# Graph attention over 4096 nodes: adjacency units of 128 rows by half the columns, and high masks before low masks at the ends of a superstep

### What does this kernel compute?

```python
h = maximum(layernorm(x), 0)                 # x: 4096 x 128 float32
H = h @ W_w.T + W_b
e = (H @ a_src)[:, None] + (H @ a_dst)[None, :] + a_b
e = where(adj == 0, -inf, e)                 # adj: 4096 x 4096 int32 (64 MB)
e = where(e >= 0, e, 0.2 * e)
out = x + softmax(e, axis=1) @ H
```

### Which lines change?

A unit becomes 128 rows (32 of each of the four row quarters of the superstep) by half of the columns of each quarter: four units cover steps 0 to 3 of a superstep, the other four cover steps 4 to 7. Its contiguous piece in memory is 2 KB, before it was 4 KB; a unit stays 1 MB. Each unit is transposed by one instruction, before by two. Units are turned five ahead of the step, before eight. VectorE converts two units of the first superstep, before four. The first and the last step of a superstep do their 16 high matmuls first, then their 16 low ones, and high banks are given free by ScalarE's eviction alone.

```diff
 # constants and views
-    DVE_HALVES = (0, 2, 4, 7)
+    DVE_HALVES = (0, 2)
+    LEAD_UNITS = 5
-    AHEAD = 16 + DIVIDE + RING
-    FULL = C - -(-AHEAD // 8)
+    AHEAD = 8 + DIVIDE + LEAD_UNITS + RING
     ADDED, STORED = AHEAD + 2, AHEAD + 3
+    FULL = C - -(-STORED // 8)
-    adj_q = adj.rearrange("(h i c a k) (q j) -> c k h q a i j", h=2, i=2, c=C, a=B, k=K, q=Q)
+    adj_q = adj.rearrange("(i c a k) (q e j) -> c e k q a i j", i=Q, c=C, a=B, k=K, q=Q, e=2)
-        raw = sb("raw", [P, RING, 2, 1024], i32)
+        raw = sb("raw", [P, RING, Q, 512], i32)
 # SyncE (GpSimd alike, for the other two column quarters)
-            def load(h, c, k, pair, home=raw, landed=raw_in):
-                    sp.dma_start(home[B * q:B * q + B, h % RING], adj_q[c, k, pair, q]).then_inc(landed[h % RING], 16)
+            def load(u, ss, e, k, home=raw, landed=raw_in):
+                    sp.dma_start(home[B * q:B * q + B, u % RING], adj_q[ss, e, k, q]).then_inc(landed[u % RING], 16)
 # ScalarE: prologue
+            spread_s(3)
+            spread_s(4)
-            signs_of(0, 0, 0, BUILD_SIGNS[0])
-            spread_s(3)
-            signs_of(1, 1, 0, BUILD_SIGNS[1])
-            spread_s(4)
-            convert(5)
+            signs_of(0, 0, 0, ACT_SIGNS[0])
+            convert(4)
...
-            convert(6)
 # ScalarE: loop
                 def bytes_of(m, r):
+                    u = r + LEAD_UNITS
...
-                    act.wait_ge(halves_turned, 8 * m + (r + 5))
+                    act.wait_ge(halves_turned, 8 * m + (u - RING + 1))
                 def evict(m):
                     for k in range(K):
-                        if k < K - 1:
-                            act.wait_ge(group_done, 3 * m + (k + 1))
-                        else:
-                            act.wait_ge(steps_used, 8 * m + (8 + RING))
+                        act.wait_ge(hi_done, 4 * m + (k + 1))
...
                 for r in range(LEAD, LEAD + 8):
-                    step(C - 2, r, turn=r < 8)
+                    step(C - 2, r)
 # VectorE
-            def turn(parity, r):
-                for i in range(2):
-                    last = V.transpose(at_v[:, parity, r // 2, 2 * (r % 2) + i],
-                                       adj8[:, r % RING, 1024 * i:1024 * i + 1024].bitcast(u32)
-                                       .rearrange("p (c b) -> p c b", c=C))
-                last.then_inc(halves_turned, 1)
+            def turn(parity, u):
+                V.transpose(at_v[:, parity, u // K, u % K],
+                            adj8[:, u % RING, :].bitcast(u32).rearrange("p (i c b) -> p i c b", i=Q, c=K)
+                            ).then_inc(halves_turned, 1)
...
             products(0)
-            turn_first(5)
-            products(1)
-            turn_first(6)
-            tables_lo(0)
-            convert(7)
-            turn_first(7)
-            dve.wait_ge(halves_turned, 8)
+            dve.wait_ge(halves_turned, K)
             masks_of(0, 1, AT[:, 0, 0, :])
+            turn_first(4)
...
                 def turn_next(m, parity, r):
-                    if r == 8:
-                        dve.wait_ge(masks_ready, 8 * m + 8)
-                    dve.wait_ge(raw_converted, 8 * m + (r + 9 - OF_DVE))
-                    turn((parity + r // 8 + 1) % 2, r % 8)
+                    u = r + LEAD_UNITS
+                    if u % K == 0 and not (isinstance(m, int) and m == 0):
+                        dve.wait_ge(masks_ready, 8 * m + (u - 12))
+                    dve.wait_ge(raw_converted, 8 * m + (u + 1 - OF_DVE))
+                    turn((parity + u // 8) % 2, u % 8)
...
                     for k in range(K):
-                        dve.wait_ge(ga_ready, 4 * m + (k + 1))
+                        dve.wait_ge(ga_ready, 4 * m + (k + 5))
+                        if k < K - 1:
+                            dve.wait_ge(lo_done, 3 * m + (k + 1))
+                        else:
+                            dve.wait_ge(steps_used, 8 * m + (8 + RING))
...
-                    if c == 0:
-                        dve.wait_ge(halves_turned, 8 * ss + 8)
+                    if c % K == 0:
+                        dve.wait_ge(halves_turned, 8 * ss + (c + K))
...
                 dve.wait_ge(AC_ready, 1)
+                tables_lo(0)
+                products(1)
                 products(2)
 # TensorE
+                def edge_step(ss, c):
+                    masks = masks_for(ss, c)
...
+                    for part, free, done in ((0, ga_ready, hi_done), (1, banks_free, lo_done)):
+                        for g in range(K):
+                            if c == 0:
+                                pe.wait_ge(free, 4 * ss + (g + 1))
+                                pe.sem_inc(pe_gate, 1)
+                            for k in range(K):
+                                last = T.matmul(ps[:, 4 * part + g, 0:2 * PAD], masks[part][:, k, P * g:P * g + P],
+                                                tables[:, K * c + k, part], start=c == 0 and k == 0,
+                                                stop=c == C - 1 and k == K - 1)
+                            if c == C - 1 and (part == 0 or g < K - 1):
+                                last.then_inc(done, 1)
+                    last.then_inc(steps_used, 1)
                 with pe.Fori(0, C - 1) as ss:
-                    for c in range(C):
+                    edge_step(ss, 0)
+                    for c in range(1, C - 1):
                         step(ss, c)
+                    edge_step(ss, C - 1)
+                edge_step(C - 1, 0)
```

More of the change, by code:

```diff
@@ L102, in graph_attention_kernel @@
         BD = BD_words[:].bitcast(f16).rearrange("p (t x y f) -> p t x y f", t=TILES, x=2, y=2)
-        early = BD_words[:, TILES * 2 * PAD - RING * 2048:TILES * 2 * PAD].rearrange("p (h i j) -> p h i j", h=RING, i=2)
+        early = BD_words[:, TILES * 2 * PAD - RING * 2048:TILES * 2 * PAD].rearrange(
+            "p (u i j) -> p u i j", u=RING, i=Q)
         nt_col = sb("nt_col", [P, TILES])
@@ L202, in graph_attention_kernel @@
         steps_used = sem("steps_used")
-        group_done = sem("group_done")
+        hi_done = sem("hi_done")
+        lo_done = sem("lo_done")
         last_hi = sem("last_hi")
@@ L238, in _ @@
                                  x_v[q, :, 2 * i:2 * i + 2, :]).then_inc(x_in[i], 16)
-            def load(h, c, k, pair, home=raw, landed=raw_in):
+            def load(u, ss, e, k, home=raw, landed=raw_in):
                 for q in SP_PART:
-                    sp.dma_start(home[B * q:B * q + B, h % RING], adj_q[c, k, pair, q]).then_inc(landed[h % RING], 16)
[L245 to L251, removed]
+                    sp.dma_start(home[B * q:B * q + B, u % RING], adj_q[ss, e, k, q]).then_inc(landed[u % RING], 16)
+            for u in range(RING):
+                load(u, 0, 0, u)
+            for u in range(RING, 8):
+                load(u, 0, 1, u % K, early, early_in)
+            for u in range(8, EARLY):
+                sp.wait_ge(*converted(u - 8))
+                load(u, 1, 0, u % K)
             sp.wait_ge(flag_ready, 1)
@@ L268, in loads @@
                         sp.wait_ge(raw_converted, 8 * m + (r - RING + 1 - OF_DVE))
-                        load(r, m + r // 8, r % 8 // 2, r % 2)
+                        load(r, m + r // 8, r % 8 // K, r % K)
                 loads(0, EARLY, STORED)
@@ L289, in _ @@
                     sp.wait_ge(raw_by_pool[i], FILL * 2)
+                    sp.wait_ge(early_in[i], FILL)
+                    sp.wait_ge(early_by_pool[i], FILL)
                 sp.sem_inc(g_out_stored, 16)
@@ L387, in _ @@
             nc.scalar.activation(BD_col[:, 1], t_col, ACT.Exp, bias=glob[:, 1:2], scale=SLOPE).then_inc(BD_ready, 1)
-            convert(6)
             def tables_hi(c):
                 act.wait_ge(prod_ready, c + 1)
-                act.wait_ge(*converted(RING + c // 2))
+                act.wait_ge(raw_converted, LEAD_UNITS - OF_DVE + c // 2)
                 nc.scalar.activation(BD[:, K * c:K * c + K, :, 0, :],
@@ L406, in _ @@
             with act.If(fast == 1):
+                act.sem_inc(ga_ready, 4)
                 def bytes_of(m, r):
-                    act.wait_ge(raw_in[r % RING], m * (2 * FILL) + (FILL * (r // RING) + 2 * FILL))
-                    act.wait_ge(raw_by_pool[r % RING], m * (2 * FILL) + (FILL * (r // RING) + 2 * FILL))
-                    act.wait_ge(halves_turned, 8 * m + (r + 5))
+                    u = r + LEAD_UNITS
+                    home, landed, by_pool, fills = raw, raw_in, raw_by_pool, m * (2 * FILL) + FILL * (u // RING)
+                    if isinstance(m, int) and m == 0 and u < 8:
+                        home, landed, by_pool, fills = early, early_in, early_by_pool, FILL
+                    act.wait_ge(landed[u % RING], fills)
+                    act.wait_ge(by_pool[u % RING], fills)
+                    act.wait_ge(halves_turned, 8 * m + (u - RING + 1))
                     act.sem_inc(act_gate, 1)
```

(67 more changed lines are left out.)

### Where does the old version spend its time?

How to read it: one execution, slowest core, us unless ns; L and a number is a source line. 1 busy time by engine, 2 the same in 40 slices (tenths; PEclk the granted TensorE clock), 3 DMA queues, 4 the chain that set the end, 5 groups by cost and what they waited for, 6 DMA issues and landing times. The chain is left out here.

```text
span 303.5 us, 6844 instructions
## 1 busy us (share of the span) xinstructions
PE 263.1 (87%) x2230; PEld 223.7 (74%) x2230; DVE 267.9 (88%) x614; ACT 238.2 (78%) x275; POOL 71.9 (24%) x132
## 2 busy tenths in 40 slices
PE   0689664967889987999899989998999799999993
PEld 0678442756678876888788878887888688888882
DVE  2988689999998789989998899899978998999945
ACT  3098998999959798969897989798969998953411
POOL 0914101221205231432142224321423230000000
PEclk9999997899999999999999999999999999999998
DMA  7999999999979999999999999999999997010011
GB/s 225 236 296 300 303 307 265 225 263 258 230 160 211 294 303 301 287 294 295 302 277 258 287 288 288 301 302 302 268 287 301 275 306 233 0 37 1 2 35 38
DMA packets 23649, 71.64 MB, mean 236 GB/s; under 512 B 4945, under 2 KB 5329, under 8 KB 23633
## 3 DMA queue, kind: packets, MB, share of 16 engines
q1 hardware_dynamic: 12656, 36.78, 44.8%
q0 software_dynamic: 10240, 33.56, 40.6%
q10 hardware_dynamic: 736, 1.11, 1.2%
HBM read 69.34 MB, written 2.10 MB: 235 GB/s over the span
## 5 line engine op out<-in xcount | busy, mean ns | idle before, releaser
L990 PE MATMUL ps<-BD,hi_mask 128*128 128x258 f16 x992 | 225.1, 274 | 18.7 <-DVE acc L729 7.5
L992 PE MATMUL ps<-BD,lo_mask 128*128 128x258 f16 x992 | 225.1, 275 | 0.0
L990 PEld LDWEIGHTS ps<-BD,hi_mask 128*128 128x128 fp8e4 x992 | 97.9, 99 | 37.2 <-issue 23.2
L414 ACT ACTIVATE adj<-raw 128x2048 fp8e4<-128x2048 int32 x56 | 105.6, 1899 | 14.1 <-DMA raw<-in_adj 13.1
L879 POOL DMA_DIRECT2D raw<-in_adj x120 | 67.5, 565 | 176.4 <-ACT adj L414 154.4
L992 PEld LDWEIGHTS ps<-BD,lo_mask 128*128 128x128 fp8e4 x992 | 97.2, 98 | 15.0
L375 ACT ACTIVATE lo_mask<-s_bc,H 128x512 int8 (+1 forms) x104 | 82.3, 854 | 5.6 <-PE ps L992 5.6
L656 DVE TENSOR_SCALAR lo_mask<-s_bc,nt_col 128x512 uint8 (+1 forms) x152 | 68.0, 510 | 0.0
L523 DVE STREAM_TRANSPOSE AT<-adj 128x256 uint32<-128x256 uint32 x128 | 48.6, 417 | 4.1 <-ACT adj L414 4.0
L664 DVE SCALAR_TENSOR_TENSOR lo_mask<-AT,lo_mask 128x512 uint32<-128x512 uint32 x64 | 43.0, 672 | 8.1 <-ACT lo_mask L375 7.5
L667 DVE SCALAR_TENSOR_TENSOR hi_mask<-AT,lo_mask 128x512 uint32<-128x512 uint32 x64 | 44.3, 692 | 2.2
(11 more groups left out here) (102 smaller groups left out, 135.6 us busy)
## 6 DMA issues: line engine op xcount, KB each, us to landing
raw<-in_adj SPq DMA_DIRECT2D x120, 256.0 KB, 9.2
raw<-in_adj POOLq DMA_DIRECT2D x120, 256.0 KB, 10.2
BD<-in_adj SPq DMA_DIRECT2D x8, 256.0 KB, 21.0
BD<-in_adj POOLq DMA_DIRECT2D x8, 256.0 KB, 24.4
out<-res SPq DMA_DIRECT2D x28, 64.0 KB, 8.8
x_sb<-in_x ACTq DMA_DIRECT2D x8, 128.0 KB, 4.4
x_sb<-in_x SPq DMA_DIRECT2D x8, 128.0 KB, 4.8
out<-res SPq DMA_DIRECT2D x6, 32.0 KB, 1.7
```

Source lines behind the costliest of these rows:

```text
L414: nc.scalar.activation(adj8[:, r % RING, :], raw[:, r % RING].rearrange("p s j -> p (s j)"), ACT.Sign, saturate=False).then_inc(raw_conver ...
L990: T.matmul(ps[:, g, 0:2 * PAD], his[:, k, P * g:P * g + P], tables[:, K * c + k, 0], start=first, stop=final)
L992: last = T.matmul(ps[:, 4 + g, 0:2 * PAD], los[:, k, P * g:P * g + P], tables[:, K * c + k, 1], start=first, stop=final)
```

### What were the times without the change?

| what | before |
|---|---|
| median of 3 runs | 304.78 us |
| profiled execution: time / span | 305.16 us / 303.5 us |
| granted TensorE clock, mean | 0.985 |
| TensorE matmul busy | 263.1 us (87%), 2230 matmuls |
| VectorE busy | 267.9 us (88%) |
| ScalarE busy | 238.2 us (78%) |
| DMA | 71.64 MB in 23649 packets, mean 236 GB/s |

### Did it help?

Run time went up by 2.4%.

The changed kernel takes 311.37 us (median of 4, 310.6 to 314.56) against 304.52 us, a ratio of 1.0238 with the interval 1.0137 to 1.0339. The profiled execution has a span of 309.6 us at a mean granted clock of 0.984.

A forecast was written before the change was run, and what follows sets the result against it. The prediction took TensorE to bound the loop, with VectorE and the adjacency stream close behind. Gains of 3.9 us (start), 5 us (superstep turn) and 2 us (tables) sum to 10.9 us, so 294; it predicted 293 us, range 284 to 302.

The forecast's parts named there:

- 2 KB pieces cost no more per byte: Adjacency loads: judged by q10, 1.2% for 1.11 MB against 40.6% for 33.56 MB in q0, smaller pieces add no time.
- the other side: Adjacency stream: if 2 KB pieces were 15% slower, it would end 35 us later, kernel near 320 us; slower given 0.08.
- the stream leaves room for the forecast: Adjacency stream: its end near 260 us, with fewer steps to follow, allows the 10.9 us gain but no more.
- The margin: End of the kernel: 8 steps were said to follow the end of the adjacency stream near 260 us.
- The steps given back: End of the kernel: with units five ahead, 3 steps fewer must follow the stream, 3 x 3.54 = 10.6 us.
- High masks before low masks at the turn of a superstep: Turn of a superstep: covers most of the 7.5 us high matmuls waited for VectorE's sums, 5 us gained.
- The earlier start: Start of the loop: with four units enough for step 0, TensorE starts near 46.4 us, not 50.3; 3.9 us gained.
- the building of the tables: Table building: two conversions leave VectorE and three turns come later; half of the unspent part gives 2 us.

### Why was the prediction wrong?

The forecast was 293 us, the kernel takes 311.4. The main cause is the 2 KB pieces of the adjacency loads. With 4 KB pieces and all else of the change as it is, the kernel took 293.2 us; the pieces cost 18 us and everything else in the change gains between 10 and 11.

- **The step that failed: "2 KB pieces cost no more per byte".** The prediction took it from the small queue q10, with 1.11 MB, and so put the cost of the small pieces at nothing in its sum; it named a stream 15% slower, with a kernel near 320 us, as the other side, and gave a slower kernel a chance of 0.08. In the loop SyncE's queue and GpSimd's queue compete for full DMA engines. There SyncE's packets doubled for the adjacency (12656 to 20848 in all) and its packet time rose from 2175 to 2432 us, 31 ns per added packet, 16 us over 16 engines; the pairs of kernels that differ in the pieces alone give 30 to 45 ns. Between 110 and 230 us the rate is 305 GB/s with 4 KB and 274 GB/s with 2 KB, and a MB takes 64.2 us of SyncE's queue in place of 54.0.
- **The kernel before gave no warning.** The node features of q10 did not move alone, as the prediction has it: between 2 and 6 us q10 took 44.2% of the 16 engines' time and SyncE's queue 53.1%. In the loop SyncE's queue also stores the results in 2 KB pieces; still it took 57.4 us for a MB against 56.9 in GpSimd's queue. In the trace a 2 KB packet of these stores took 98 ns on average between 110 and 230 us, less than half of the 233 ns of a 4 KB packet of loads in the same queue. With the adjacency in 2 KB pieces a 2 KB packet of that queue took 130 ns, where half of a 4 KB packet took 110 ns once the pieces were 4 KB again. So the price goes with these loads and not with every small packet. The loads read rows that lie apart in memory, the features and results lie in stretches of 64 KB; whether that is the reason was not tested.
- **Which queue pays.** GpSimd's packets stayed at 10240 in every kernel. The Trainium skill, "DMA: Bandwidth & Descriptors", section "SWDGE vs HWDGE vs iDMA", has a packet of GpSimd's software queue at preferably no more than 4096 bytes and at most 64 descriptors. The unchanged count agrees. The same page of the Trainium skill, section "Queues, rings and completion order", has each engine take turns between queues a packet at a time. The landings agree: SyncE's went from 9.2 to 11.1 us and GpSimd's from 10.2 to 8.3 us, so by the medians the half that a unit waits for is SyncE's. With 4 KB in SyncE's queue alone the kernel took 298.4 us: 13 of 18 us. GpSimd's half costs the other 4 to 5 us at an equal number of packets; with only its pieces at 2 KB each of its 4 KB packets took 226 ns between 110 and 230 us, against 220 with 4 KB pieces on both queues. Why stays open. That each added packet costs something of itself is the reading that fits the two halves best; that the reading of shorter pieces from memory costs it was not ruled out.
- **That the stream leaves room for the forecast was right only for 4 KB.** The margin was given as 8 steps after the end of the stream. It is 10 to 11, since ScalarE converts three steps ahead of TensorE (last conversion done at 261.4 us, last matmul near 298.7); in the changed kernel it is 7 (279.1 and 304.2 us). The stream of the changed kernel still kept ScalarE waiting at 270 us, ten past the end of the old one, and the kernel ended at 309.6. The steps given back did not make up for it.
- **The gap at the start was not foreseen.** With units turned five ahead the ring's first slot comes free a second time 11 us later, and the stream drops to 49 GB/s between 54 and 62 us. It looks like the culprit and is not: with 4 KB the gap is longer and the kernel 18 us faster; with the old lead put back at 2 KB the gap is gone and the kernel takes 314.2 us.
- **The gains were there, and that their sum fits is in part luck.** Forecast was 10.9 us; with 4 KB pieces and the rest of the change 10.8 us were measured by the medians (303.95 to 293.20), 10.5 by the ratio. The parts were not as forecast. High masks before low masks at the turn of a superstep: 5 us forecast; alone in the kernel before it gave 7.2 us by the medians and 5.7 by the ratio. The earlier start and the building of the tables: 3.9 and 2 us forecast; lead, early start and fewer conversions together gave 3.3 us (296.47 to 293.20). The start did come earlier, the first mask matmul at 45.3 us in place of 50.3. The tables gave little: between 60 and 80 us TensorE did 131 matmuls with 4 KB and 126 before, which at 0.111 us each is 0.6 us by this estimate. Its busy time rose from 14.5 to 16.5 us there, more than five matmuls account for, at a granted clock of 0.91 in place of 1.00. The single transpose per unit was not tried apart; with the new layout of units it is what remains of 7.5 us after 7.2, nothing that could be told from zero.

### What carries over to other kernels?

Where the DMA engines are full, count packets per queue and not only bytes. Halving the contiguous piece of a load can be a cost of its own even at 2 KB (here 30 to 45 ns per added packet), and here it fell mostly on SyncE's hardware queue. Take the price of a small piece from the loads in question: a run that changes nothing but the memory that they read and the length of its pieces measured it here (316.2 against 304.5 us), while other transfers in 2 KB pieces, in the first microseconds and in the loop itself, did not show it. Work out how many steps follow the last conversion before counting on slack. An order of matmuls that lets one half of the banks be emptied under the other half is worth having by itself: it took 7.2 us off by the medians (304.51 to 297.31) without touching anything else.

### What did the runs show of the hardware?

- A load from SyncE in 2 KB pieces makes a packet for each piece; the same pattern from GpSimd kept its 10240 packets, with 2 KB or 4 KB pieces of memory.
- Packets of 2 KB in one queue do not all cost the same: between 110 and 230 us those of the stores of results took 98 ns each, and when the loads of the adjacency had them too, the mean was 130 ns. A 4 KB packet of these loads took 233 ns in the kernel before and 221 ns in the changed kernel with 4 KB pieces.
- A DMA share of 1.03 to 1.05 says "full", not how fast: 305 and 274 GB/s both stood under it, the slower one under the higher share. The Trainium skill, "DMA: Bandwidth & Descriptors", section "Specifications", puts the least size for full rate at 512 B; here 2 KB cost 10% of the rate against 4 KB, and the measurement decides.
- With a stream of 301 to 305 GB/s TensorE ran 118.8 to 119.0 of 120 us, with VectorE busy 113 to 114 us and ScalarE 110 to 111: neither of them held it.
